# A graph network kernel on one core: key sums copied out of PSUM by two engines in turn

**Trace summary.** How to read it: one execution, slowest core, us unless ns; L and a number is a source line. 1 busy time by engine, 2 the same in 40 slices (tenths; PEclk the granted TensorE clock), 3 DMA queues, 4 the chain that set the end, 5 groups by cost and what they waited for, 6 DMA issues and landing times.

```text
span 923.2 us, 19397 instructions
## 1 busy us (share of the span) xinstructions
PE 799.4 (87%) x6517; PEld 538.8 (58%) x6518; DVE 546.9 (59%) x1002; ACT 387.5 (42%) x888; POOL 192.0 (21%) x182
## 2 busy tenths in 40 slices
PE   0589967999899999999999999473699999999991
PEld 0455554564344544444444446472699999999980
DVE  6889986761841351111511248598577777777760
ACT  1568867541021121110211132660466666666660
POOL 4401210000011001110000011100254444444431
PEclk9999969999999999999999999655799999999996
DMA  9100000000000000000001353841132333222324
GB/s 292 32 1 1 2 1 1 2 1 2 1 0 0 1 0 1 0 0 1 0 1 45 124 193 138 310 152 45 30 46 45 48 49 51 46 45 45 47 38 125
DMA packets 32269, 45.27 MB, mean 49 GB/s; under 512 B 3285, under 2 KB 28165, under 8 KB 32037
## 3 DMA queue, kind: packets, MB, share of 16 engines
q1 hardware_dynamic: 22936, 32.45, 10.3%
q0 software_dynamic: 8768, 12.20, 8.2%
q10 hardware_dynamic: 524, 0.10, 0.1%
HBM read 33.59 MB, written 13.70 MB: 51 GB/s over the span
## 4 chain that ended last, share of the span: by engine, by line
PE 73%; DVE 16%; ACT 5%; issue 2%; DMA 1%; SPq 1%; POOL 0%; POOLq 0%; DVEq 0%; ACTq 0%
PE ps L1435 26%; PE ps L1229 13%; PE ps L1230 13%; PE ps L1231 13%; DVE mem L638 3%; DVE mem L758 2%; PE ps L1485 2%; DVE mem L654 1%; DVE mem L640 1%; PE ps L1266 1%; DVE mem L645 1%; PE ps L1508 1%; PE ps L1479 1%; ACT mem L1054 1%; DVE mem L582 1%
## 5 line engine op out<-in xcount | busy, mean ns | idle before, releaser
L1229 PE MATMUL ps<-mem 128*128 128x128 f16 (+3 forms) x1376 | 328.6, 264 | 10.8 <-DVE mem L756 3.9
L1230 PE MATMUL ps<-mem 128*128 128x128 f16 (+3 forms) x1376 | 330.6, 265 | 0.0
L1231 PE MATMUL ps<-mem 128*128 128x128 f16 (+3 forms) x1376 | 330.2, 264 | 0.0
L1435 PE MATMUL ps<-mem 128*128 (+2 forms) x1200 | 255.4, 374 | 1.1 <-DVE mem L524 1.1
L1435 PEld LDWEIGHTS ps<-mem 128*128 128x128 f16 x1200 | 117.3, 98 | 136.5 <-ACT mem L1054 1.2
L1229 PEld LDWEIGHTS ps<-mem 128*128 128x128 f16 (+1 forms) x1376 | 135.0, 98 | 42.4 <-issue 7.8
L1231 PEld LDWEIGHTS ps<-mem 128*128 128x128 f16 (+1 forms) x1376 | 135.2, 98 | 31.8
L1230 PEld LDWEIGHTS ps<-mem 128*128 128x128 f16 (+1 forms) x1376 | 135.0, 98 | 28.8
L1203 ACT ACTIVATE mem<-ps,mem 128x128 f32<-128x128 f32 x352 | 101.1, 382 | 86.2 <-PE ps L1231 86.2
L771 DVE TENSOR_TENSOR mem<-ps,mem 128x512 f32 (+2 forms) x30 | 19.0, 674 | 188.0 <-PE ps L1435 187.2
L472 POOL TENSOR_TENSOR mem<-mem 128x512 f32<-128x512 f32 (+1 forms) x30 | 38.0, 1286 | 392.2 <-ACT mem L1143 285.1
(11 more groups left out here) (267 smaller groups left out, 807.3 us busy)
## 6 DMA issues: line engine op xcount, KB each, us to landing
mem<-L_ffn_W SPq DMA_DIRECT2D x16, 1024.0 KB, 7.5
ysum<-mem SPq DMA_DIRECT2D x5, 512.0 KB, 9.1
xrows<-mem SPq DMA_DIRECT2D x5, 512.0 KB, 7.2
out<-ysum SPq DMA_DIRECT2D x4, 625.0 KB, 7.0
mem<-x SPq DMA_DIRECT2D x2, 768.0 KB, 5.7
mem<-L_gnn_W SPq DMA_DIRECT2D x3, 512.0 KB
mem<-L_gnn_Wf SPq DMA_DIRECT2D x4, 256.0 KB
mem<-L_ffn_b SPq DMA_DIRECT2D x1, 1024.0 KB, 4.5
```

What stands on the lines that cost most here:

```text
L1229: pe.matmul(out_, w_hi, x_hi, start=first, stop=False)
L1230: pe.matmul(out_, w_hi, x_lo, start=False, stop=False)
L1231: return pe.matmul(out_, w_lo, x_hi, start=False, stop=last)
L1435: ins = pe.matmul(ps[:, bass.ds(2 * (c % 2) + f, 1), 0:n], g_[:, s_, f * P:(f + 1) * P], at[:, bass.ds(c * NT + s_, 1), 0:n], start=s_ == ...
```

**Timings so far.**

| what | value |
|---|---|
| time, median of 3 | 924.16 us (923.45 to 926.72) |
| the profiled execution | 924.95 us, its span 923.2 us |
| TensorE matmul busy | 799.4 us, 87% of the span |
| VectorE busy | 546.9 us, 59% |
| ScalarE busy | 387.5 us, 42% |
| GpSimd busy | 192.0 us, 21% |
| mean granted TensorE clock | 0.938 |
| copies of key sums (L1054), ScalarE | 160, 63.0 us in all, 434 ns each |
| key-sum matmuls (L1266), TensorE | 640, 45.7 us in all |

**Reference program.**

```python
def _edge_conv(x, src, dst, W, b):
    m = jnp.concatenate([x[dst], x[src] - x[dst]], axis=-1) @ W + b
    s = jax.ops.segment_sum(m, dst, num_segments=N)
    cnt = jax.ops.segment_sum(jnp.ones((dst.shape[0],), m.dtype), dst, num_segments=N)
    return s / jnp.maximum(cnt, 1.0)[:, None]

for W, b in ((W0, b0), (W1, b1), (W2, b2)):
    h = jax.nn.relu(_edge_conv(h, src, dst, W, b))
...
# beside it, with ret the output of the attention:
h = jax.nn.gelu(ret @ w1 + b1, approximate=False)
return h @ w2 + b2 + bias
...
x = x + gnn(xn) + mix(xn)
x = x + ffn(layernorm(x))
```

**Patch.** Units below 96 are copied as before. From unit 96 on, even units are copied by ScalarE (semaphore `grp_free`) and odd ones by VectorE (semaphore `grp_free_v`); TensorE asks `copied` which semaphore and value to wait for. VectorE's copy stands behind `hot` and ahead of the subtraction or of `g_out` of the same round or tile.

```diff
--- before.py
+++ after.py
@@ -300,6 +300,11 @@
         HOT_H1 = HOT_FOLD + 3
         HOT_G = HOT_H1 + NC
         NHOT = NG // BG
+
+        def copied(u):
+            if u < H1_FROM:
+                return "grp_free", u + 1
+            return ("grp_free", H1_FROM + (u - H1_FROM) // 2 + 1) if u % 2 == 0 else ("grp_free_v", (u - H1_FROM) // 2 + 1)
         assert HOT_G + NT // 2 == NHOT
         assert SETS * (HOT_FOLD + 2) <= 3 * UC and SETS * HOT_G <= 4 * UC
         BANK = (2, 3, 0, 1)
@@ -640,6 +645,12 @@
                 v.tensor_tensor(key_hot[b % 2], iota_key.rearrange("p (o n) j -> p o n j", o=1).to_broadcast([P, BG // 2, KEYS, 2]),
                                 key_b.to_broadcast([P, BG // 2, KEYS, 2]), ALU.is_equal).then_inc(S("hot"), 1)
 
+            def count(u):
+                c, o = u // UC, UNIT * GW * (u % UC)
+                v.wait_ge(S("grp_sum"), u + 1)
+                v.tensor_copy(at[:, c * NT:(c + 1) * NT, o:o + UNIT * GW].rearrange("p s (g d) -> p s g d", d=GW),
+                              ps[:, 6 + u % 2, 0:UNIT * KEYS].rearrange("p (g s d) -> p s g d", g=UNIT, d=GW)).then_inc(S("grp_free_v"), 1)
+
             def variances(j):
                 v.wait_ge(S("kv_sq"), j + 1)
                 v.tensor_reduce(kst[:, j % 2].rearrange("p t s -> p (t s)"), kv_sq[:, j % 2].rearrange("p t (s c) -> p (t s) c", c=HC), AX_X, ALU.add).then_inc(S("kv_var"), 1)
@@ -696,12 +707,18 @@
                 c, f = divmod(i, 2)
                 if i in H1_HOT:
                     hot(H1_HOT[i])
+                if i == 0:
+                    v.wait_ge(S("w_lo"), NSPLIT)
+                for u in H1_UNITS[i]:
+                    if u % 2:
+                        count(u)
                 v.wait_ge(S("h1_hi"), i + 1)
                 v.tensor_tensor(h1_lo[:, 4 * c:4 * c + 4, f, :], h1f[:, f].rearrange("p (t n) -> p t n", n=P), h1_hi[:, 4 * c:4 * c + 4, f, :], ALU.subtract).then_inc(S("h1_lo"), 1)
             v.wait_ge(S("acc"), NT)
             for t in range(NT):
                 if t % 2 == 0 and HOT_G + t // 2 + 1 < NHOT:
                     hot(HOT_G + t // 2 + 1)
+                count(SETS * HOT_G + 2 * t + 1)
                 g_out(v, 0, t, t % 4)
             v.wait_ge(S("grp_sum"), NU)
             v.tensor_tensor(deg_hot, iota_gw.rearrange("p (o d) j -> p o d j", o=1).to_broadcast([P, NG // 2, GW, 2]),
@@ -1107,7 +1124,8 @@
                 a.wait_ge(S("h1f"), i + 1)
                 a.activation(h1_hi[:, 4 * c:4 * c + 4, f, :], h1f[:, f].rearrange("p (t n) -> p t n", n=P), ACT.Copy).then_inc(S("h1_hi"), 1)
                 for u in H1_UNITS[i]:
-                    count(u)
+                    if u % 2 == 0:
+                        count(u)
 
             def g_high(l, t, u):
                 a.wait_ge(S("g"), NT * l + t + 1)
@@ -1116,7 +1134,7 @@
             a.wait_ge(S("h1_lo"), 2 * NC)
             for t in range(NT):
                 g_high(0, t, t % 4)
-                counts(HOT_G + t // 2, 2 * (t % 2), 2 * (t % 2) + 2)
+                count(SETS * HOT_G + 2 * t)
             with a.If(unsorted(a) > 0):
                 any_barrier(a, 1)
                 any_barrier(a, 2)
@@ -1260,7 +1278,8 @@
                 if q == 0:
                     pe.wait_ge(S("hot"), b + 1)
                 if u >= 2:
-                    pe.wait_ge(S("grp_free"), u - 1)
+                    sem, value = copied(u - 2)
+                    pe.wait_ge(S(sem), value)
                 for i in range(UNIT):
                     k, j = divmod(UNIT * q + i, 2)
                     ins = pe.matmul(ps[:, 6 + u % 2, i * KEYS:(i + 1) * KEYS], src_hot[b % 2][:, k, :, j], key_hot[b % 2][:, k, :, j], start=True, stop=True)
@@ -1437,7 +1456,9 @@
                     ins.then_inc(S("agg"), 1)
 
                 if l == 0:
-                    pe.wait_ge(S("grp_free"), NU)
+                    for u in (NU - 2, NU - 1):
+                        sem, value = copied(u)
+                        pe.wait_ge(S(sem), value)
                     neighbours(0, 512)
                     pe.wait_ge(S("deg_hot"), 1)
                     for c in range(NC):
```

**Predicted.** It took ScalarE's chain to bound the inner layer, TensorE the node products. Inner-layer losses and gains nearly cancel, the last tile is about nothing: 924.16 - 0.4 = 923.8 us, 8 in 10 between 920.8 and 926.0.

**Effect.** Run time stayed within half a per cent, up by 0.27%.

| | kernel before | with the change |
|---|---|---|
| median of 20 | 923.66 us (921.01 to 927.10) | 926.82 us (923.98 to 930.24) |
| the profiled execution, its span | 924.95 us, 923.2 us | 925.34 us, 923.6 us |
| VectorE / ScalarE busy | 546.9 / 387.5 us | 554.8 / 377.1 us |
| first gelu to first output of the node products | 25.78 us | 27.09 us |
| first to last output of the node products | 44.61 us | 44.60 us |

The ratio is 1.0027, 95% interval 1.0014 to 1.0040: slower by 0.27%, or 2.5 us (1.3 to 3.7); the two medians are 3.2 us apart. The two profiled executions differ by less than that, because each is one draw from a spread of some 6 us. The last three rows are differences of start times in the two traces; where the clock is full they repeat within 0.03 us from trace to trace of one kernel, so they tell more than the spans.

A forecast was written before the change was run, and what follows sets the result against it.

The forecast's parts named there:

- VectorE's copy in the fifth and tenth rounds waits behind subtraction and one-hots: Inner layer: 3.0 us after the previous round's conversion, where ScalarE needed 2.3; each round loses 0.6 to 0.7 us.
- the third and eighth rounds give back 0.5 to 0.6 us each: Inner layer: these rounds begin with an even unit and gain 0.5 to 0.6 us by fewer copies ahead.
- the 0.4 us that its sum took off: Whole kernel: net gain subtracted from 924.16 us to give 923.8 us.
- the last tile costs nothing: End of node products: a copy precedes VectorE's two outputs, ScalarE has one copy fewer; about nothing in sum.
- TensorE sets the pace of the node products, and VectorE has room: Node products: TensorE busy for all of 46 us; VectorE rises from 30 to 38 of 46 us.
- VectorE's copy at 0.4 us: Both stages: each copy moved to VectorE estimated at 0.4 us, near ScalarE's 0.34 to 0.38.
- The forecast's way to slower, 926.6 us: VectorE's copy takes 0.6 us or more, queues with one-hots: 12 times 0.2 us; slower by over 0.5% had chance 0.08.

**Why the prediction was wrong.**

The prediction was 923.8 us, no change, with 926.0 us as the upper end. Measured were 926.82 us, slower by 0.27% (0.14 to 0.40%). The main cause that the runs show: in the inner layer VectorE's copies stand behind its one-hots, which lengthens that stage by 1.31 us, from 25.78 to 27.09; with one copy each in the fifth and tenth rounds put ahead of the one-hots, TensorE's wait there fell from 2.35 to 0.48 us, and from the third gelu to the first output of the node products it took 21.47 us, against 23.55 with the change and 21.99 before.

- That VectorE's copy in the fifth and tenth rounds waits behind subtraction and one-hots, 3.0 us against ScalarE's 2.3: right. Measured were 3.05 and 2.4 us, and each of these rounds with the one before it became 0.79 us longer, where 0.6 to 0.7 was forecast. In the trace with the change the key sums of unit 105 were ready at 150.80 us, and VectorE copied them only at 152.96, behind the subtraction and the two one-hots that stand ahead in its program. The Trainium skill (PSUM — Partial Sum Buffer, Engine vs sequencer instructions) states the rule: the queues of ScalarE, VectorE and GpSimd are strict FIFO. The trace agrees.
- That the third and eighth rounds give back 0.5 to 0.6 us each, by fewer copies ahead: this is the step that failed. With the rounds that lead to them they gave 0.25 and 0.02 us. In the third and eighth the loop from gelu over conversion, one copy, TensorE's unit and product to the next gelu is 3.38 us before and after; ScalarE's second copy was never in it. The short rounds did fall from 1.9 to 1.6 us, but the next gelu then waited for TensorE, or TensorE for VectorE's next copy. When the engines were exchanged, the loss moved to the third and eighth rounds and left the fifth and tenth, so it goes with the order and not with the number of copies. The forecast's own terms, two rounds that lose 0.6 to 0.7 us each and two that gain 0.5 to 0.6, come to about +0.2 us; the 0.4 us that its sum took off is worked out nowhere.
- That the last tile costs nothing: mis-sized. VectorE's copy of the last unit stands ahead of its two outputs, and the sum over neighbours starts 0.27 us later. With the split in the node products alone the same 0.28 us showed (1.60 against 1.32), and with the inner layer alone none (1.31).
- That TensorE sets the pace of the node products, and VectorE has room: right. Their 20 outputs took 44.60 us against 44.61, with VectorE at 38.12 of 46 us, as forecast.
- VectorE's copy at 0.4 us: right as the distance to the next instruction (0.41 us); its own time is 0.49 us against ScalarE's 0.43. The Trainium skill (VectorE: DVE Perf Modes, The TRN2 errata) gives 120 cycles and, without a faster mode, one per element at 0.96 GHz for PSUM to SBUF, an estimate of 0.46 us here; the trace has 0.49.
- The forecast's way to slower, 926.6 us, lies near the measured time by luck. It rested on a copy of 0.6 us or more, 12 times 0.2 us too long. The copy holds VectorE for 0.41 us, and the loss sits in the two rounds where TensorE waits for one-hots as well as a copy.

In sum the chain of waits is longer by 1.31 + 0.27 = 1.58 us, inside the interval of 1.3 to 3.7 us. It is not all that was measured: the unaltered change, timed again, was 0.56% slower (0.39 to 0.72%), and the split in the inner layer alone 0.60% (0.40 to 0.80%), where the chain gives 0.17 and 0.14%. What the rest is stays open. Idle products in TensorE's two long waits hardly lowered it (927.46 against 927.82 us), which settles little, because the experts' stage, that the edit does not touch, was 1.5 to 2.1 us longer in both traces with them. The half clock around 241 us is in two of three traces of the kernel before as well. Executions also differ by some 2 us in when the clock comes back ahead of the inner layer, in both kernels; from ScalarE's last output of the attention to the first gelu it is 10.3 to 12.3 us in the traces with the change and 10.3 to 11.9 in those without. That stretch lies ahead of the first changed copy. The mean granted clock was lower where the rest was large: 0.935 in the repeat of the change and 0.933 in the split in the inner layer, against 0.938 in the kernel before, timed beside each. Of 23 executions of the kernel before, the nine at 0.940 or more took 922.2 us on average and the seven at 0.935 or less 924.3, so a lower clock can hold a part of the rest. Whether the change makes it lower, or chance did, so few traces can't tell.

**What to carry to other kernels.**

Moving work to an engine with idle time is paid by where it lands in that engine's order: a short copy that another engine waits for belongs ahead of long work that nobody needs yet. Before counting a removed instruction as gain, follow the loop from one wait to the same wait in the next round; only what lies in that loop counts. When differences of a fraction of a per cent are in question, compare distances between fixed points of the traces, which here repeat within 0.03 us, beside the times, which spread over 6 us.

**What the runs showed of the hardware.**

After a wait of 2.33 us for VectorE, ending at 151.15 us, TensorE ran its next products at 0.43 us instead of 0.22 in the trace with the engines exchanged; after two waits of 2.35 us in the change as it was given it stayed at full clock. A wait of 2.54 us, which ends at 239 to 243 us, was followed by half clock in two of three traces of the kernel before (granted 0.57 from 240 to 244 us in one, 0.89 and then 0.68 from 240 to 248 in the other). That cost 1.3 and 1.7 us: TensorE's second sum over neighbours began 27.8 us after the first in the trace at full clock and 29.1 and 29.5 us in the other two. The same code met the same wait with either outcome, so a single trace of each kernel can show a difference of 1 to 2 us that is none.
